# Reordering small work of three engines in a Mamba2 and gated-MLP layer

## The diff under test

Five moves of order; no instruction is added or taken away.

- GpSimd: in the first three iterations the product with the triangle (`tri_times_a`) goes ahead of `end_decays`.
- ScalarE: the rounding of pair `U0` moves from iteration 2 to iteration 3; that of `U0+1` stays in iteration 4.
- ScalarE: in iteration 2 the four convolution Silus go ahead of the first gate tile's Silu.
- VectorE: the rest of pair `U0` moves from iteration 2 to 3, that of `U0+1` from iteration 5 to 4.
- VectorE: the joins of the last two banks move from the second unit of a stage (`k == 1`) to the first (`k == 0`), behind the other two. The last join there waits until the whole down projection of the former stage is added.

```diff
--- before.py
+++ after.py
@@ -508,8 +508,8 @@
             end_decays(0)
             for it in range(NCH + 1):
                 if it < RAMP:
+                    tri_times_a(it + 2)
                     end_decays(it + 1)
-                    tri_times_a(it + 2)
                     state_decays(it + 1)
                     if it:
                         hidden_moments(it - 1)
@@ -967,7 +967,7 @@
                     act.activation(zs[:, half, j, :], b[:, :], ACT.Silu).then_inc(in_free, 1)
 
 
-                if i and i % 2 == 0 and n != IN_COUNT - 1 and n < IN_COUNT + 10:
+                if i and i % 2 == 0 and n != IN_COUNT - 1 and n < IN_COUNT + 8:
                     split_pair(0, half * IN_PAIRS + i // 2 + 1)
 
             def dt_exps(half):
@@ -1253,10 +1253,10 @@
                     load_carry(1)
                 if it + 1 < NCH - 1:
                     scale_x(it + 1)
-                leave_between(it, 1)
                 if it == 2:
                     for m in range(CONV - 2):
                         conv_silu(1, m)
+                leave_between(it, 1)
                 if it == 0:
                     dt_exps(1)
                 if it == 2:
@@ -1273,8 +1273,8 @@
                 if it == 2:
                     square_hid(1)
                 leave_between(it, 4)
-                if it == RAMP + 1:
-                    split_pair(0, U0 + 1)
+                if RAMP <= it < RAMP + 2:
+                    split_pair(0, U0 + it - RAMP)
                 if it + 2 < NCH:
                     bx_copy(it + 2)
                     load_carry(it + 2)
@@ -1693,10 +1693,8 @@
                     hidden(it - 1)
                 if it == 1:
                     taps(1, 3)
-                if it == 2:
-                    pair_rest(0, U0)
-                if it == RAMP + 2:
-                    pair_rest(0, U0 + 1)
+                if RAMP <= it < RAMP + 2:
+                    pair_rest(0, U0 + it - RAMP)
                 if it == 0:
                     out_weight_rest(2)
                     out_weight_rest(3)
@@ -1779,9 +1777,6 @@
                     gate_second(u - 1)
                     sums_rest(u, 1)
                     g_rest(u - 1)
-                if s and k == 1:
-                    join(s - 1, 2)
-                    join(s - 1, 3)
                 if more:
                     weight_sums(u + 1, 0)
                     weight_sums(u + 1, 1)
@@ -1793,8 +1788,8 @@
                     sums_rest(u + 1, 0)
                     raw_rest(u + 1, 1)
                 if s and k == 0:
-                    join(s - 1, 0)
-                    join(s - 1, 1)
+                    for t in range(CPH):
+                        join(s - 1, t)
                 if s and k == 1:
                     for i in range(CPH):
                         moments(s - 1, i)
```

## The program it belongs to

```python
h = res + mamba2(rmsnorm(x, ln1_w))
mlp = silu(h2 @ gate_w.T) * (h2 @ up_w.T) @ down_w.T    # h2 = rmsnorm(h, ln2_w)
x = layernorm(x + (h + mlp))
y = silu(x @ W_gate.T) * (x @ W_up.T) @ W_down.T
out = layernorm(x + y)
# in mamba2, by chunk of 128 tokens:
att = einsum('bchqn,bchkn->bchqk', Cc, Bc) * Ldec
Yd = einsum('bchqk,bchkp->bchqp', att, Xdt)
y = (Yd + Yo + D * xh) * silu(z); return y @ w_out.T
```

## The kernel as it stood

| what | value |
|---|---|
| median time | 535.32 us |
| profiled execution, its time | 535.59 us |
| its span | 533.9 us |
| TensorE matmul busy | 520.8 us (98%) |
| VectorE busy | 444.8 us (83%) |
| ScalarE busy | 331.3 us (62%) |
| GpSimd busy | 87.3 us (16%) |
| granted TensorE clock, mean | 0.998 of full speed |
| TensorE idle, 120 to 128 us | 0.84 us |
| TensorE idle, 128 to 140 us | 0.47 us |
| TensorE idle at 468.28 us | 0.37 us |

### Profiler output for the unedited kernel

How to read it: one execution, slowest core, us unless ns; L and a number is a source line. 1 busy time by engine, 2 the same in 40 slices (tenths; PEclk the granted TensorE clock), 3 DMA queues, 4 the chain that set the end, 5 groups by cost and what they waited for, 6 DMA issues and landing times.

```text
span 533.9 us, 8791 instructions
## 1 busy us (share of the span) xinstructions
PE 520.8 (98%) x3259; PEld 457.9 (86%) x3259; DVE 444.8 (83%) x659; ACT 331.3 (62%) x516; POOL 87.3 (16%) x136
## 2 busy tenths in 40 slices
PE   7999999999999999999999999999999999999995
PEld 5886678777789999999999999999999989989983
DVE  4896899996677989878997898798978998988765
ACT  6688748862755745655577666556576666575642
POOL 5403404663300000000060000000600000140003
PEclk9999999999999999999999999999999999999999
DMA  8565523311303333322233332223333124222602
GB/s 268 170 201 180 190 89 110 101 39 35 123 1 119 119 119 119 116 82 77 84 118 119 120 111 87 75 86 119 119 118 116 68 77 157 103 71 104 217 2 79
DMA packets 15370, 58.81 MB, mean 110 GB/s; under 512 B 1984, under 2 KB 2016, under 8 KB 12256
## 3 DMA queue, kind: packets, MB, share of 16 engines
q1 hardware_dynamic: 14256, 56.40, 30.7%
q10 hardware_dynamic: 1072, 1.85, 1.1%
HBM read 53.51 MB, written 4.73 MB: 109 GB/s over the span
## 4 chain that ended last, share of the span: by engine, by line
PE 86%; DVE 7%; issue 3%; ACT 2%; DMA 1%; SPq 0%; POOL 0%; ACTq 0%; POOLq 0%; DVEq 0%
PE bank L544 27%; PE bank L546 26%; PE bank L545 26%; DVE xbc L1389 3%; PE bank L551 1%; PE bank L643 1%; PE bank L668 1%; DMA resid<-in_x 1%; PE bank L664 1%; PE bank L672 1%; DVE pair_lo L1354 1%; DVE act_lo L1378 1%; PE bank L638 0%; DVE wo_lo L1362 0%; PE bank L563 0%
## 5 line engine op out<-in xcount | busy, mean ns | idle before, releaser
L544 PE MATMUL bank<-t_hi,pair_hi 128*128 128x256 f32 x276 | 78.2, 283 | 0.8 <-issue 0.4
L545 PE MATMUL bank<-t_lo,pair_hi 128*128 128x256 f32 x276 | 77.3, 280 | 0.0
L546 PE MATMUL bank<-t_hi,pair_lo 128*128 128x256 f32 x276 | 77.2, 280 | 0.0
L544 PE MATMUL bank<-down_hi,g_hl 128*128 128x512 f32 x196 | 76.8, 392 | 0.1
L545 PE MATMUL bank<-down_lo,g_hl 128*128 128x512 f32 x196 | 76.4, 390 | 0.0
L546 PE MATMUL bank<-down_hi,g_hl 128*128 128x512 f32 x196 | 76.4, 390 | 0.0
L544 PE MATMUL bank<-act_hi,pair_hi 128*128 128x512 f32 (+1 forms) x204 | 72.3, 355 | 0.6 <-ACT sg L1187 0.5
L546 PE MATMUL bank<-act_hi,pair_lo 128*128 128x512 f32 (+1 forms) x204 | 69.8, 342 | 0.0
L545 PE MATMUL bank<-act_lo,pair_hi 128*128 128x512 f32 (+1 forms) x204 | 69.6, 341 | 0.0
L1086 ACT ACTIVATE down_hi<-down_raw 128x1024 fp32r<-128x1024 f32 (+1 forms) x23 | 24.0, 1041 | 70.0 <-PE bank L546 70.0
L1588 DVE TENSOR_TENSOR pair_lo<-pair_raw,pair_hi 128x1024 fp32r<-128x1024 f32 x48 | 58.5, 1219 | 0.0
(11 more groups left out here) (198 smaller groups left out, 1314.6 us busy)
## 6 DMA issues: line engine op xcount, KB each, us to landing
raw<-in_units SPq DMA_DIRECT2D x24, 1024.0 KB, 4.8
down_raw<-in_downs SPq DMA_DIRECT2D x22, 512.0 KB, 3.3
pair_raw<-in_pairs SPq DMA_DIRECT2D x14, 512.0 KB, 4.4
pair_rests<-pair_lo SPq DMA_DIRECT2D x5, 512.0 KB, 4.9
pair_lo<-pair_rests SPq DMA_DIRECT2D x5, 512.0 KB, 3.4
resid<-in_x SPq DMA_DIRECT2D x8, 256.0 KB, 6.5
down_raw<-in_firsts_w SPq DMA_DIRECT2D x8, 256.0 KB, 4.6
out<-resid SPq DMA_DIRECT2D x8, 256.0 KB, 2.9
```

The source lines that it names most:

```text
L544: pe.matmul(dst, w_hi, m_hi, start=start, stop=False, skip_group_check=shared)
L545: pe.matmul(dst, w_hi, m_lo, start=False, stop=False, skip_group_check=shared)
L546: return pe.matmul(dst, w_lo, m_hi, start=False, stop=stop, skip_group_check=shared)
```

## On the chip

Run time went up by 0.53%.

The changed kernel took 538.19 us (median of five, 536.97 to 538.68) against 535.23 us before: ratio 1.0053, 95% interval 1.0039 to 1.0068, so it is 2.1 to 3.6 us slower. TensorE does the same work; it only waits more.

What follows compares the result with a forecast made beforehand. The matrix engine, busy 520.8 of 533.9 us, was taken to bound the kernel. 535.3 - 0.84 (shortened chunk wait) + 0.6 (joins at the third stage end) = 535.1 us, range 534.1 to 536.2.

Steps and rivals of the forecast that it cites:

- The subtraction for the first pair: VectorE's rest of the first gate/up pair, moved one iteration later, past 97 us; its delay was expected to be absorbed.
- VectorE's packed stretch: VectorE's path after 97 us, where the first pair's subtraction lands; the forecast expected the delays there to be absorbed.
- the attention addition: VectorE addition of 1.30 us, stretched from about 0.7 by GpSimd; starting 1.1 us later was to mostly give back the stretch.
- The subtraction for the second pair: VectorE's 1.21 us rest of the second gate/up pair, just before the fifth normalised chunk's wait; gain at most 0.84 us.
- the 0.84 us wait: TensorE's wait at 124.79 us to transpose the fifth normalised chunk, behind VectorE; the change could shorten it, gaining at most 0.84 us.
- the old one of 0.37 us: TensorE's idle time at 468.28 us, expected to vanish against about 0.95 us of new idle time; net cost about 0.6 us.
- The named way to a slower result: First pair's subtraction runs on 1.13 us, the 0.84 us wait grows to about 2 us; about 537.0 us; slower by over 0.2%: 0.17.

## Looking back

### Why the prediction was wrong

The forecast was 535.1 us, about no change, with a range up to 536.2 us; the kernel took 538.19 us against 535.23 us, 2.1 to 3.6 us slower by the interval. The main cause is that the change used up slack on VectorE and ScalarE that TensorE's unbroken work had hidden, and made two new waits of TensorE: 1.37 us for the fourth normalised chunk and 0.96 us for a gate tile's PSUM bank. The first comes from the two weight-pair moves: put into the kernel before alone they cost 1.45 us. The second comes from GpSimd's new order together with the Silus' new order, which cost 1.44 us alone. The joins cost 0.57 us alone. In the profile of the whole change the three are 1.51, 0.78 (a loss of 1.21 and a gain of 0.43) and 0.52 us, 2.81 us in sum.

- **TensorE bounds the kernel and its own program is unchanged, so only waits matter: right.** Its busy time is 520.8 us in both profiles.
- **The subtraction for the first pair, moved into VectorE's packed stretch, is absorbed: wrong, and one of the two steps that cost most.** The argument was that the attention addition there is stretched by GpSimd (1.30 us instead of 0.7), and that coming later would give the stretch back. With the first pair moved alone, a kernel 0.8 us slower (ratio 1.0015), that addition still took 1.38 us: the moved instruction itself held up a four-element GpSimd product (1.29 us instead of 0.20), so GpSimd's long product slid from 103.51 to 104.62 us and met the addition again. Only the addition of the next iteration was shorter, 0.79 us instead of 1.31 us. So half of the 1.04 us delay was absorbed, the other half ran on, and TensorE lost 0.60 us there.
- **The subtraction for the second pair comes one iteration earlier and shortens the 0.84 us wait, put into the sum in full: right in direction, wrong in worth.** Moved alone it cut the wait to 0.44 us, but the kernel took the same time (ratio 0.9998). Nor was its new place looked at: it stands beside GpSimd's product with the triangle. Alone it began 0.02 us ahead of that product and took 1.21 us, and GpSimd took 2.95 us for 1.90. With the first pair's move VectorE was late, GpSimd was ahead by 0.51 us, and the same subtraction took 2.46 us; the fourth normalised chunk came late, and TensorE stood idle for it 1.39 us with the pair moves alone and 1.37 us with the whole change. That is why the two moves together cost 1.50 us in this stretch and singly +0.60 and -0.18 us.
- **GpSimd's order and the Silus' order act where TensorE is fed without a gap, and give nothing: wrong, by an omission.** No gap says nothing about how much slack there is. The gate tile's bank was free 2.67 us before TensorE wanted it; either order alone left about 0.6 us and no measured difference in time (ratios 0.9997 and 0.9999), both together left none. GpSimd's order even won TensorE 0.34 to 0.43 us before 79 us, since its product no longer ran beside VectorE's convolution taps (2.31 us for three instead of 3.99 us). In the whole change the gate tile's row began 3.3 us later (88.94 instead of 85.68 us): 1.15 us because the ScalarE queue waited for GpSimd, 2.1 us for the four Silus now ahead of it. TensorE waited 0.96 us for that bank. VectorE's work behind it moved with TensorE's, so nothing of this came back.
- **The joins cost nothing at the first two stage ends and 0.6 us at the third: right.** The new wait measured 0.89 us (0.95 forecast) and the old one of 0.37 us vanished, 0.52 us net. Put in alone, the joins made the kernel 0.57 us slower (ratio 1.0012, 1.0004 to 1.0021).
- **The named way to a slower result, that the first pair's subtraction isn't absorbed but runs on, with 537.0 us: true in part.** It had 1.13 us run on and the 0.84 us wait grow to about 2 us; with the first pair moved alone 0.57 us ran on and the wait grew to 1.16 us. Of the second pair's blocked row and the late gate tile, which brought the rest, it had nothing.

What stays open: the three parts make 2.81 us, while the two profiled executions differ by 2.4 us, and where the other 0.4 us came back wasn't found. The wait for the gate tile's bank was 1.52 us with GpSimd's and the Silus' order alone and 0.96 us in the whole change; that goes back to when GpSimd's product met a VectorE subtraction near 60 us, after a row that had waited for a DMA, and no run shows how far that moves from one execution to the next.

### What to carry to other kernels

When the bounding engine shows no gap, measure the slack of each hand-over before moving work ahead of it: here two moves that each took about 2.05 us of a slack of 2.67 us were free, and both together cost 1.44 us. An instruction on VectorE that reads two SBUF operands should be placed with GpSimd's timeline beside it, since a shift of half a microsecond decided here which of the two was held up. Where parts of a change share slack, test them in pairs as well as singly.

### What the runs showed of the hardware

Which engine paid in a meeting of a VectorE subtraction (128x1024, both inputs in SBUF) and a GpSimd product turned on small shifts. With GpSimd 0.51 us ahead (110.66 against 111.17 us) it kept its 1.90 us and the subtraction took 2.46 us; with the starts 0.02 us apart (110.93 us VectorE, 110.95 us GpSimd) the subtraction kept its 1.21 us and GpSimd took 2.95 us. But a start that is only just ahead in the rows doesn't settle it: a four-element GpSimd product whose row starts 0.02 us ahead of the subtraction's (103.38 against 103.40 us, the first pair moved alone) took 1.29 us instead of 0.20 us, the subtraction kept its 1.21 us, and the 1.90 us product behind was delayed; it was so in the changed kernel too (104.20 against 104.22 us). The Trainium skill (SBUF — State Buffer, "Who interferes with whom") has it that issue order decides who blocks; the rows 0.51 us apart agree, and those 0.02 us apart are too close to tell which was issued first.
